# Two of four context subtracts of a cross attention move from VectorE to GpSimd, and two high parts move one place up in ACT's order

### What is the reference?

```python
x = x + _L0_xattn_ref(_layernorm(x), ctx_1024, ctx_1024, ...)         # layer A
...
x = x + _L1_xattn_ref(_layernorm(x), ctx_1024, fside_SxS2_0, ..., 1, 1)  # layer D

def _L0_xattn_ref(q, k, v, Wq, bq, Wk, bk, Wv, bv, Wo, bo):
    qh, kh, vh = (proj(q, Wq, bq), proj(k, Wk, bk), proj(v, Wv, bv))   # 16 heads of 32
    scores = jnp.abs(jnp.einsum('bhsd,bhtd->bhst', qh, kh) / math.sqrt(D_K))
    attn = jax.nn.softmax(scores, axis=-1)
    out = jnp.einsum('bhst,bhtd->bhsd', attn, vh)
    return concat @ Wo.T + bo
```

### What was edited?

The low parts of the third and fourth quarter are subtracted by GpSimd instead of VectorE, in both layers, with a semaphore of their own, `ctx_lo_pool`. On ACT, the high part of the third quarter moves ahead of the drain of k15, and that of the fourth from between the two exponentials to the place where the third's was. SP's loads, TensorE's first use of a quarter and the load of the output weights wait for the semaphore of the engine that makes the quarter. GpSimd makes both quarters ahead of the query copies of the same batch row.

```diff
+        LOW_DVE = 2
+        LOW_POOL = 4 - LOW_DVE
...
                 for c in range(4):
-                    sp.wait_ge(s["ctx_lo"], b * 4 + (c - 3))
+                    if c < LOW_DVE:
+                        sp.wait_ge(s["ctx_lo"], b * LOW_DVE + (c + 1 - LOW_DVE))
+                    else:
+                        sp.wait_ge(s["ctx_lo_pool"], b * LOW_POOL + (c + 1 - LOW_DVE - LOW_POOL))
...
-            sp.wait_ge(s["ctx_lo"], 4 * B)
+            sp.wait_ge(s["ctx_lo"], LOW_DVE * B)
+            sp.wait_ge(s["ctx_lo_pool"], LOW_POOL * B)
...
+            def split_ctx(b, c):
+
+                pool.wait_ge(s["ctx_hi"], b * 4 + (c + 1))
+                settle(pool)
+                cols_ = slice(c * TQ, (c + 1) * TQ)
+                pool.tensor_tensor(m.lo[:, :, cols_], m.raw[:, c], m.hi[:, :, cols_].bitcast(F32),
+                                   ALU.subtract).then_inc(s["ctx_lo_pool"], 1)
+
             pool.wait_ge(s["x_biased"], NT)
+            for c in range(LOW_DVE, 4):
+                split_ctx(0, c)
+            pool.wait_ge(s["ctx_lo_pool"], LOW_POOL)
             pool.wait_ge(s["qblk_zero"], 1)
             pool.wait_ge(s["q_ready"], NG)
             queries(0)
             with pool.Fori(1, B) as b:
+                for c in range(LOW_DVE, 4):
+                    split_ctx(b, c)
+                pool.wait_ge(s["ctx_lo_pool"], b * LOW_POOL + LOW_POOL)
...
                     if g == 2 and more:
                         split_ctx(b + 1, 1)
+                        split_ctx(b + 1, 2)
                     keys(b, k + 3)
                 if more:
-                    split_ctx(b + 1, 2)
+                    split_ctx(b + 1, 3)
                 magnitudes(b, 3, "a")
...
                 if more:
                     keys(b, 17)
-                    split_ctx(b + 1, 3)
                 exp(b, 3, 1)
...
-                            pe.wait_ge(s["ctx_lo"], b * 4 + (4 + c + 1))
+                            if c < LOW_DVE:
+                                pe.wait_ge(s["ctx_lo"], b * LOW_DVE + (LOW_DVE + c + 1))
+                            else:
+                                pe.wait_ge(s["ctx_lo_pool"], b * LOW_POOL + (LOW_POOL + c + 1 - LOW_DVE))
...
-            for c in range(4):
+            for c in range(LOW_DVE):
                 split_ctx(0, c)
...
                     scores(b, g, "a")
-                    if g == 3 and more:
-                        split_ctx(b + 1, 2)
...
                     probsT(b, g, 0)
-                    if g == 3 and more:
-                        split_ctx(b + 1, 3)
```

More of the change, by code:

```diff
@@ L230, in cross_alloc @@
                 "wq_in", "wk_in", "wv_in", "wo_in", "small_in", *(f"ctx_in{c}" for c in range(4)), "qblk_zero", "w_hi", "w_lo",
-                "ctx_hi", "ctx_lo", "q_full", "q_ready", "q_blk", "kv_full", "k_out", "v_out",
+                "ctx_hi", "ctx_lo", "ctx_lo_pool", "q_full", "q_ready", "q_blk", "kv_full", "k_out", "v_out",
                 "score_full", "score_out", "score_abs", "max_neg", "exp_done", "recip_done", "probs_ready", "probsT_full",
```

### What did one profiled run look like?

One profiled execution on the slowest core, in us unless ns is written; L12 is line 12 of the kernel. 1 busy time (PEld: TensorE's weight loads), 2 busy tenths in 40 slices (PEclk: granted clock), 3 DMA queues, 4 the chain that ended last, 5 costly groups with the idle time before them and its releaser, 6 DMA issues.

```text
span 2997.5 us, 46275 instructions
## 1 busy us (share of the span) xinstructions
PE 2732.3 (91%) x18830; PEld 2059.3 (69%) x18830; DVE 1511.3 (50%) x2199; ACT 1409.8 (47%) x1949; POOL 314.5 (10%) x220
## 2 busy tenths in 40 slices
PE   7999999999997787999999999998966687799996
PEld 5788787888775474788888888885422233588885
DVE  4423522532436553253244235324699816488887
ACT  4545644654544221354344335333444325377874
POOL 1000000000000001000000000000088620200001
PEclk9999999999998898999999999999989899799998
DMA  3101101100002112111011011002000040599996
GB/s 149 45 1 45 45 2 44 45 34 12 15 1 107 45 71 87 60 46 34 12 45 45 1 45 45 1 15 87 33 0 0 0 163 3 195 357 356 356 356 207
DMA packets 72837, 240.67 MB, mean 80 GB/s; under 512 B 9624, under 2 KB 10264, under 8 KB 62528
## 3 DMA queue, kind: packets, MB, share of 16 engines
q1 hardware_dynamic: 71376, 233.78, 21.8%
q0 software_dynamic: 1280, 4.20, 0.4%
HBM read 225.83 MB, written 12.12 MB: 79 GB/s over the span
## 4 chain that ended last, share of the span: by engine, by line
PE 77%; DVE 11%; ACT 5%; issue 4%; DMA 2%; POOL 1%; DVEq 0%; SPq 0%; ACTq 0%; POOLq 0%
PE banks L496 19%; PE banks L484 17%; PE banks L504 6%; PE banks L2192 5%; PE banks L2168 5%; PE banks L539 5%; DVE banks L1687 3%; PE banks L554 2%; PE banks L863 2%; PE banks L1137 2%; DVE E_weighed L1696 1%; PE banks L442 1%; PE banks L1180 1%; PE banks L609 1%; PE banks L1608 1%
## 5 line engine op out<-in xcount | busy, mean ns | idle before, releaser
L670 DVE TENSOR_REDUCE A_maxima<-A_probs 128x1 f32<-128x402 f32 (+1 forms) x192 | 128.5, 704 | 406.2 <-ACT A_probs L333 404.5
L668 DVE CUSTOM_DVE_ANT_0 D_probs<-banks,D_score_bias 128x402 f32<-128x402 f32 (+1 forms) x192 | 131.4, 712 | 384.9 <-PE banks L504 298.4
L2325 DVE TENSOR_TENSOR F_w_lo<-F_raw,F_w_hi 128x2048 fp32r<-128x2048 f32 x120 | 272.0, 2290 | 63.9 <-ACT F_w_hi L1988 62.1
L1988 ACT ACTIVATE F_w_hi<-F_raw 128x2048 fp32r<-128x2048 f32 x120 | 226.4, 1918 | 20.9 <-PE banks L2112 16.7
L1599 PE MATMUL banks<-E_weighed,ident 128*128 128x512 f32 x256 | 144.4, 714 | 70.7 <-POOL E_weighed L1449 51.0
L484 PE MATMUL banks<-A_ctx_hi,A_wk_hi 128*128 128x402 f32 x512 | 189.7, 370 | 7.4 <-DVE A_ctx_lo L641 6.2
L484 PE MATMUL banks<-D_ctx_hi,D_wk_hi 128*128 128x402 f32 x512 | 189.7, 370 | 6.2 <-DVE D_ctx_lo L641 6.2
L484 PE MATMUL banks<-D_ctx_hi,D_wk_lo 128*128 128x402 f32 x512 | 177.4, 346 | 0.0
L484 PE MATMUL banks<-A_ctx_hi,A_wk_lo 128*128 128x402 f32 x512 | 177.4, 346 | 0.0
L484 PE MATMUL banks<-D_ctx_lo,D_wk_hi 128*128 128x402 f32 x512 | 176.2, 344 | 0.0
L484 PE MATMUL banks<-A_ctx_lo,A_wk_hi 128*128 128x402 f32 x512 | 176.1, 344 | 0.0
(11 more groups left out here) (434 smaller groups left out, 6145.6 us busy)
## 6 DMA issues: line engine op xcount, KB each, us to landing
F_raw<-in_F_w_dram SPq DMA_DIRECT2D x120, 1024.0 KB, 5.9
A_ctx_raw<-in_ctx_dram SPq DMA_DIRECT2D x32, 804.0 KB, 4.4
D_ctx_raw<-in_ctx_dram SPq DMA_DIRECT2D x32, 804.0 KB, 4.7
C_w_raw<-in_C_w_qkv_dram SPq DMA_DIRECT2D x4, 1536.0 KB, 7.3
slot_rows_in<-F_tok SPq DMA_DIRECT2D x1, 3840.0 KB, 20.4
F_rows_in<-slot_rows_in SPq DMA_DIRECT2D x15, 256.0 KB, 5.2
slot_rows_out<-F_rows_out SPq DMA_DIRECT2D x14, 256.0 KB, 5.6
F_w_in<-in_F_w_in_dram SPq DMA_DIRECT2D x1, 3072.0 KB, 10.1
```

The source lines that it names most:

```text
L668: ins = dve.tensor_tensor_reduce(dst, src, side, 1.0, NEG, ALU.add, ALU.max, mx)
L670: ins = dve.tensor_reduce(mx, m.p[:, j, t0:t0 + n], AX.X, ALU.max)
L1988: act.activation(m.whi[j][:, n % 2, :], m.raw[j][:, n % 2, :], ACT.Copy).then_inc(s[f"w{j + 1}_hi"], 1)
L2325: dve.tensor_tensor(m.wlo[j][:, n % 2, :], m.raw[j][:, n % 2, :], m.whi[j][:, n % 2, :].bitcast(F32), ALU.subtract).then_inc(s[f"w{j + 1}_ ...
```

### How long did it take before?

| | |
|---|---|
| runs | 2999.19 us median of 3 (2998.22 to 3003.23) |
| profiled execution | 2999.34 us, span 2997.5 us |
| TensorE (PE) busy | 2732.3 us, 91% |
| VectorE (DVE) busy | 1511.3 us, 50% |
| ScalarE (ACT) busy | 1409.8 us, 47% |
| GpSimd (POOL) busy | 314.5 us, 10% |
| context loads, each layer | 32 of 804 KB, 4.4 us (A) and 4.7 us (D) to landing |
| one batch row, layer A | 106.4 us, PE busy 104.7 |
| one batch row, layer D | 105.5 us, PE busy 104.5 |

### Faster or slower?

New time over old: 0.9928, so faster.

The changed kernel took 2980.6 us (median of 4 runs, 2978.05 to 2982.03) where the kernel before took 3000.94 us beside it: a ratio of 0.9928 [0.9916, 0.9941], 20.3 us faster. The forecast was 2976 us in a range of 2971 to 2990. The profiled execution after took 2982.01 us (span 2980.2).

A forecast was written before the change was run, and what follows sets the result against it. TensorE's waits at batch changes in cross-attention layers A (no score bias) and D (score bias) were taken as the bound; 7 x (1.87 + 1.48) = 23.4 us off 2999.3 gave 2976 us, range 2971 to 2990.

The forecast's parts named there:

- The bound and the two losses: TensorE's losses per batch to the late second scaling (1.02 us in A, 0.25 in D) and fourth low part (1.19, 1.23).
- GpSimd's price: One low-part subtract on GpSimd takes 3.59 us, extrapolated from rows of 512 and 1024 elements, against VectorE's 1.82 us.
- the slack: Time for GpSimd's two subtracts before TensorE is delayed: 7.68 us in A, 7.46 in D.
- The allowance of up to a us: GpSimd's subtract takes up to a us more where VectorE's second subtract still runs.
- The exclusion: GpSimd's subtract waits for VectorE's subtracts and holds up VectorE's scaling (1.06 us), whichever comes first.
- the maxima take no part: Assumed that VectorE's maxima, with one input, neither hold GpSimd's subtract nor are held by it.
- The magnitudes: ACT's magnitudes come 1.04 us later, costing A's upper-half scores 0.34 us per batch and D nothing.
- rival 1: The magnitudes cost A the whole 1.04 us per batch: 18.6 us gained, 2980.8 us; chance 0.11.
- The sum: Seven batch changes gaining 1.87 us in A and 1.48 in D: 23.4 us off 2999.3, giving 2976 us.
- What was costed at nothing: First-batch GpSimd subtracts ahead of the queries (covered by 9.09 us of key products in A), SP's loads, added GpSimd instructions: 0 us.

The follow-up runs named there:

- e1: Kernel before with only ACT's new order, all four low parts still on VectorE; 2991.88 us, ratio 0.9970 to the kernel before.
- e2: Changed kernel with ACT's order put back, leaving only the two subtracts on GpSimd; 2997.24 us, ratio 0.9986 to the kernel before.
- e4: Changed kernel with GpSimd making the fourth quarter's low part twice over; 2995.32 us, ratio 0.9981 to the kernel before.
- e5: On e3, the second quarter's low part also moved to GpSimd, three of four there; 2984.46 us, ratio 0.9948 to the kernel before.
- e3: Changed kernel with the last group's first magnitudes on ACT ahead of the fourth quarter's high part; 2975.67 us, ratio 0.9915 to the kernel before.
- e6: Changed kernel with the second half of the scores issued head by head instead of alternating heads; 2979.5 us in one run.

### Why the prediction came out

**The bound and the two losses: right.** The 1.02 and 1.19 us of A and the 0.25 and 1.23 us of D are gone, each at its place. e1 and e2 show whose they are: ACT's order ends the late scaling, GpSimd the late low part, and neither half does both.

**GpSimd's price: 3.30 us for 3.59, without effect.** The line through two shapes was 0.29 us too dear. Either value lies inside the slack, as the 1.4 us left in A show, so the end didn't move. The allowance of up to a us for VectorE's second subtract was right (4.03 us).

**The exclusion: right, and needed.** e2, e4 and e5 show the scaling held by GpSimd's subtract, and e4 in D a subtract held by the scaling. The changed kernel stays clear of it in A and is touched by it in D, off the path. That the maxima take no part, which was only assumed, holds too: two long ones together take 1.89 us in the middle of e5's three subtracts (444.67) and 1.89 us in the next group of the changed kernel (464.46), where GpSimd does nothing. The Trainium skill, page "SBUF — State Buffer", section "Who interferes with whom", says both: whichever engine issues first keeps the other out for its whole instruction, and on trn2 a TENSOR_REDUCE never contends. The rows agree.

**The magnitudes: the term that was mis-sized, 0.73 us for 0.34.** That they come some 1.04 us later was right (their lead over the second half's scores shrank by 0.94 us, and these scores are 0.09 us late themselves), and so was that D pays nothing. Wrong was that "the second head is wanted 0.39 us after 451.43 (a quarter of the eight matmuls' 1.55 us)". Both heads are wanted at once: the first head runs alone from 448.34 to 448.98, 0.64 us, and the first head itself is 0.09 us late. e3 measures the whole as 0.73 us per batch, and e6 shows the pairs. It lies between the 0.34 us of the forecast and the 1.04 us of rival 1.

**The sum.** The forecast's 23.4 us less 7 x 0.39 is 20.7; the loops gave 21.6, since A got back 0.1 us more per batch than its two losses and D 0.01. A's 0.1 us is the late first scaling of the kernel before, which the forecast didn't count; that it made up for part of the 0.39 is luck. From the profiled 2999.34 us that is 2977.7; the medians of 2980.6 and 2978.9 us agree with it within the interval of the ratio (17.7 to 25.2 us of 3000.94). That the first median lies on rival 1's 2980.8 us is no evidence for it: its mechanism would have taken another 7 x 0.31 us inside the loops.

**What was costed at nothing stayed so.** In the first batch of A the scores start 9.04 us after the first key product (34.60 to 43.64), as before (32.90 to 41.92), so GpSimd's pair ahead of the queries is covered. In these two layers no wait of TensorE names GpSimd.

### What carries over to other kernels?

Moving work to a slower engine pays where its result is wanted late, but look at what the two engines exclude: here the move is worth 4 us alone and 12 us on top of an order that keeps GpSimd's work clear of VectorE's scalings. When a step is moved ahead of another on a queue, ask when each consumer of the delayed step is wanted, and read that from starts in an undisturbed stretch and not by dividing its length by its instructions. Then look whether the delayed step can simply go first: e3 does that with one line moved, for another 5 us in the loops.

### What did the runs show of the hardware?

- A scaling held by GpSimd ends 0.85 to 0.86 us behind it (e2, e4, e5, and layer D of the changed kernel) and not its own 1.06 us. Why it is less stays open.
- A scaling that already waits takes its turn in the 0.07 us between two GpSimd subtracts, and the second of them then takes 3.97 us in place of 3.34 (e4, layer D). One that issues 0.12 us after the second one's start waits for the whole of it (e4, layer A).
- The score matmuls of the two heads, of 64 rows each, start in pairs 0.34 us apart in either order of issue (e6).
- The granted clock ahead of A's first batch was 0.91 in one execution and 1.00 in another of the same code, worth 1.7 us; over the nine profiles such a slow start cost 0 to 3.0 us.
